# Causal masking of the maximum tiles: from TensorE products to a VectorE add-and-maximum

**Profiler page.** One profiled execution on the slowest core, in us unless ns is written; L12 is line 12 of the kernel. 1 busy time (PEld: TensorE's weight loads), 2 busy tenths in 40 slices (PEclk: granted clock), 3 DMA queues, 4 the chain that ended last, 5 costly groups with the idle time before them and its releaser, 6 DMA issues. The chain is left out here.

```text
span 2736.8 us, 51134 instructions
## 1 busy us (share of the span) xinstructions
PE 2495.9 (91%) x15360; PEld 1589.8 (58%) x15361; DVE 1395.3 (51%) x2587; ACT 1026.9 (38%) x2089; POOL 872.8 (32%) x1532
## 2 busy tenths in 40 slices
PE   2999989999999989998999999999999999918998
PEld 2654665457554765466545755476547654606887
DVE  2565345633654356534563455436653565336665
ACT  2245314451345224531445134522453245314333
POOL 2223232323223232322232322323232321234665
PEclk9999999999999999998999999999999999959999
DMA  8522143314431242314231443134321421044443
GB/s 293 142 75 77 61 144 90 101 55 124 117 86 63 76 150 75 103 45 143 80 100 55 126 115 94 63 89 141 82 87 56 141 76 54 24 159 155 151 151 119
DMA packets 131024, 283.03 MB, mean 103 GB/s; under 512 B 33026, under 2 KB 42242, under 8 KB 128452
## 3 DMA queue, kind: packets, MB, share of 16 engines
q1 hardware_dynamic: 100920, 208.62, 25.4%
q0 software_dynamic: 28304, 70.64, 8.7%
q10 hardware_dynamic: 1536, 0.53, 0.1%
HBM read 133.04 MB, written 47.53 MB: 66 GB/s over the span
## 5 line engine op out<-in xcount | busy, mean ns | idle before, releaser
L700 ACT ACTIVATE probs<-score 128x512 f32<-128x512 f32 (+3 forms) x1216 | 566.8, 493 | 602.7 <-PE score L1006 588.3
L753 DVE TENSOR_REDUCE tile_max<-maxp 128x1 f32<-128x512 f32 (+3 forms) x784 | 499.6, 658 | 326.4 <-PE maxp L995 237.3
L945 PE MATMUL proj<-xt,w_qk 128*128 128x512 f32 x1536 | 455.1, 411 | 60.6 <-DMA w_qk<-w_qk_parts 49.3
L571 POOL TENSOR_SCALAR_AFFINE_SELECT probs<-probs 128x256 f32<-128x256 f32 x512 | 214.6, 421 | 876.7 <-ACT probs L700 874.8
L1006 PE MATMUL score<-q_stack,k_stack 97*128 97x512 f32 (+2 forms) x1216 | 452.1, 397 | 20.0 <-ACT probs L700 19.9
L991 PE MATMUL maxp<-k_stack,q_stack 96*128 96x512 f32 (+2 forms) x1024 | 367.4, 390 | 13.2 <-DVE tile_max L753 8.9
L945 PEld LDWEIGHTS proj<-xt,w_qk 128*128 128x128 f32 x1536 | 290.8, 196 | 114.5 <-DMA w_qk<-w_qk_parts 49.0
L1026 PE MATMUL y_ps<-probs,v 128*32 128x512 f32 (+3 forms) x3072 | 330.8, 503 | 2.1 <-DVE rows L776 1.7
L1026 PE MATMUL den_ps<-probs,ones_f 128*32 128x512 f32 (+3 forms) x3072 | 321.5, 490 | 0.0
L1006 PEld LDWEIGHTS score<-q_stack,k_stack 97*128 97x128 f32 x1216 | 231.1, 194 | 113.6 <-ACT probs L700 74.2
L991 PEld LDWEIGHTS maxp<-k_stack,q_stack 96*128 96x128 f32 x1024 | 201.6, 197 | 127.3 <-DVE tile_max L753 67.3
(11 more groups left out here) (147 smaller groups left out, 2890.8 us busy)
## 6 DMA issues: line engine op xcount, KB each, us to landing
w_qk<-w_qk_parts SPq DMA_DIRECT2D x64, 512.0 KB, 3.5
q_stack<-w_vo_parts SPq DMA_DIRECT2D x16, 2048.0 KB, 8.7
q_stack<-parts SPq DMA_DIRECT2D x512, 64.0 KB
k_stack<-parts SPq DMA_DIRECT2D x512, 64.0 KB
got<-dispatched SPq DMA_DIRECT2D x75, 257.0 KB, 2.6
xt_raw<-x_t SPq DMA_DIRECT2D x32, 512.0 KB, 4.1
q_stack<-parts POOLq DMA_DIRECT2D x256, 64.0 KB, 2.2
k_stack<-parts POOLq DMA_DIRECT2D x256, 64.0 KB, 2.2
```

Of the source, the lines that this page charges most:

```text
L571: nc.gpsimd.affine_select(out=block, in_=block, compare_op=ALU.is_ge, fill=0.0, base=0, pattern=[[0, 2], [1, P]], channel_multiplier=-1)\
L700: nc.scalar.activation(probs[:, 4 * (n % PROBS) + h, c:BANK], score_bank(u, 4 * j + h)[:, c:BANK], ACT.Exp, scale=SCALE).then_inc(exp_done ...
L753: nc.vector.tensor_reduce(tile_max[:, j, heads[0]:heads[-1] + 1, qb], tiles, AX.X, ALU.max)\
L945: mm = nc.tensor.matmul(proj[bank][:, :], w_qk[:, o, ws, k, :], xt[:, xs, k, t * BANK:(t + 1) * BANK], start=c == 0, stop=c == 3 * KT - 1)
```

**Starting point.**

- time, median of 3 runs: 2729.68 us (2727.98 to 2731.58)
- profiled execution: its time, its span: 2738.57 us, 2736.8 us
- granted TensorE clock, mean: 0.959
- TensorE busy, products: 2495.9 us (91%)
- VectorE busy: 1395.3 us (51%)
- ScalarE busy: 1026.9 us (38%)
- GpSimd busy: 872.8 us (32%)

**Reference program.**

```python
Q, K, V = x @ W_Q.T, x @ W_K.T, x @ W_V.T          # split into 16 heads of 32
attn = einsum('bhqd,bhkd->bhqk', Q, K) * scale
attn = where(tril, attn, -inf)
probs = softmax(attn, axis=-1)                      # takes off the largest of each row
y = einsum('bhqk,bhkd->bhqd', probs, V)
x = layernorm(x + y @ W_O.T)
x = layernorm(x + expert[top1](x) * weight)         # router, then one expert for each token
```

**Modification.** The products with the triangle are dropped. The triangle becomes a 512-column mask in SBUF, zero in its first 384 columns. For each head of a diagonal tile VectorE reads the scores and the last `cols` columns of the mask, adds them, writes the sum back into the bank, and accumulates the maximum, in one `tensor_tensor_reduce`. A diagonal tile of four heads so takes four VectorE operations, and one of two heads two, where one `tensor_reduce` served the whole bank. Tiles off the diagonal keep their `tensor_reduce`.

```diff
-        ident_b = sb("ident_b", [P, P], BF16)
-        mask_qk = sb("mask_qk", [P, P], BF16)
+        mask_qk = sb("mask_qk", [P, BANK], BF16)
...
-            link(nc.gpsimd.tensor_copy(ident_b[:, :], ident[:, :]))
             link(nc.gpsimd.affine_select(out=mask_qk[:, :], in_=mask_qk[:, :], compare_op=ALU.is_gt, fill=0.0,
-                                         base=0, pattern=[[1, P]], channel_multiplier=-1))
+                                         base=P - BANK, pattern=[[1, BANK]], channel_multiplier=-1))
...
                 def reduce_tile(u, i):
-                    qb, heads, j, cols, _ = MAX_TILES[i]
-                    tiles = max_bank(u, i)[:, 0:len(heads) * cols].rearrange("p (h c) -> p h c", c=cols)
+                    qb, heads, j, cols, diag = MAX_TILES[i]
+                    bank = max_bank(u, i)
                     dve.wait_ge(max_full.sem, max_full.at(b, MTILES * u + i + 1))
-                    nc.vector.tensor_reduce(tile_max[:, j, heads[0]:heads[-1] + 1, qb], tiles, AX.X, ALU.max)\
-                        .then_inc(max_free.sem, 1)
+                    if diag is None:
+                        nc.vector.tensor_reduce(tile_max[:, j, heads[0]:heads[0] + 1, qb], bank[:, 0:cols], AX.X, ALU.max)\
+                            .then_inc(max_free.sem, 1)
+                        return
+                    hold(dve, held_dve)
+                    for place, h in enumerate(heads):
+                        tile = bank[:, place * cols:(place + 1) * cols]
+                        top = nc.vector.tensor_tensor_reduce(
+                            out=tile, in0=tile, in1=mask_qk[:, BANK - cols:BANK], scale=1.0, scalar=-3.0e38, op0=ALU.add,
+                            op1=ALU.max, accum_out=tile_max[:, j, h:h + 1, qb])
+                    top.then_inc(max_free.sem, 1)
...
-                        if diag is not None:
-                            mm = nc.tensor.matmul(bank[:, place * cols + diag:place * cols + diag + P], ident_b[:, :], mask_qk[:, :],
-                                                  start=False, stop=True, skip_group_check=True)
                     mm.then_inc(max_full.sem, 1)
```

**Predicted.** TensorE was taken to bound units 1 to 3, with openings closer between TensorE and VectorE. Openings give about zero and units 1 to 3 keep 75 us: 2730 - 75 = 2655 us, within 2605 to 2725 us.

**Outcome.** Run time went down by 2.5%.

The changed kernel takes 2661.9 us (median of 8 runs, 2659.54 to 2665.34), the kernel before 2728.83 us in the same comparison: a ratio of 0.9753, 95% interval 0.9738 to 0.9768, some 67 us. The profiled execution took 2672.37 us and spans 2670.6 us.

The account below looks back on a forecast made before the run.

Parts of the forecast that it names:

- The price of a triangle: On TensorE, a triangle product costs about 0.12 us between starts; removing 1,024 saves 123 us.
- VectorE's extra time: In each unit, 32 new operations take 15.7 us against some 14 for 22 reductions; about 3 us more, 90 in all.
- the holds: VectorE's holding of the banks, counted without its own figure in the about 3 us more for a unit.
- The openings give nothing: In batch openings, with unit 0's tiles, VectorE becomes the bound; 31 us of gain against growing waits, about zero.
- The forecast's own row of an opening: Profile row for a batch's opening: TensorE busy 29.98 and VectorE 24.48 of 35 us, each waiting in turn.
- The other units keep 75 of their 92 us: In units 1 to 3, TensorE saves 92 us of triangles and 75 us reach the kernel time.
- The strongest way to the other side: New operation costs some 0.3 us more, banks held 10 us longer a unit; about 2790 us; slower had chance 0.12.

**Why the prediction was right, and where two of its steps missed.**

The main cause: TensorE bounds the stages with maximum tiles, and the change took 1,024 products of 0.12 us from it. With the products dropped and VectorE left as it was, the kernel took 2645.7 us against 2730.3 (84.6 us less); with VectorE's new operation put in and the products kept, 2754.5 us (24 us more). The two add up to 60 us less, the change gave 67. Where the parts of the gain came from was foreseen less well than their sum.

In what follows the opening of a batch holds the maximum tiles of unit 0, and three stretches behind it, each ending with the transpose of a unit's row maxima, those of units 1 to 3.

1. *The price of a triangle* (forecast 0.12 us, read from the starts in the timeline, not from its recorded 0.23 us) was right. Score products of 256 columns start 0.120 us apart once the triangles are gone; from triangle to triangle it was 0.246 us (medians at full clock). At 0.123 us the 1,024 triangles come to 126 us.

2. *VectorE's extra time* (forecast 3 us a unit, 90 us in all) was somewhat high: the page shows 55.7 us more (1395.3 to 1451.0), and by the starts of its operations some 2.3 us a unit, 74 us in all. The forecast's own rows gave 1.7 us a unit (15.7 less 14); the rest of its 3 us was for the holds, which no row prices. The rate was right, about 1 ns a column: from start to start an operation of 128 columns takes 0.25 us and one of 512 takes 0.65, so (0.65 - 0.25)/384 = 1.04 ns for a column and 0.12 us fixed; a plain reduction (0.60 at 512 columns, 0.47 at 384) has 0.07 us fixed at that rate. The Trainium skill, "Vector Engine (DVE) Microarchitecture Reference", section 5.2, puts built-in operations at 1.04 ns a column and about 75 ns each after overlap; the reductions here agree. The new operation is dearer by 0.05 us, and the trace shows what it has more: each one is followed by a read of the accumulator (1,024 instructions of 140 ns, most of it overlapped). That an operation which writes out its accumulator is two instructions also stands in the Trainium skill, "VectorE: DVE Perf Modes", section "Two Vector instructions with no wait between them"; the trace agrees.

3. *The openings give nothing* (forecast: they become VectorE's, 31 us of gain lost to growing waits) missed: they gave 18 us of the 66 by which the two traces differ. With the products dropped and VectorE left as it was, the mean opening went from 32.79 to 29.25 us, 28 us over the eight batches; VectorE's new operation took 10 us of this back (30.54 us). The forecast holds in the first batch, where the opening ran at a granted clock of 0.99 and 1.00 and went from 26.04 to 27.08 us, VectorE busy for 24.89 and 26.31 us of it. In the other seven batches the opening had part of its time at the lower of TensorE's two levels, 1.2 GHz: means from 0.85 to 0.95 before. There TensorE was the busier of the two engines, neither filled the opening, and a triangle cost more: in one such stretch of the kernel before, 0.45 us from triangle to triangle, and 0.21 us between two score products of the changed kernel at that level, so 0.24 us for a triangle. One such opening before and after:

```profile
367.92:403.43 35.51, 29.38 (x128) 19.87 (x126) 25.23 (x44) 2.39 (x4) 13.25 (x20) 0.86 0.48 148
```

```profile
361.94:392.67 30.73, 24.71 (x95) 15.76 (x94) 26.39 (x86) 2.39 (x4) 13.14 (x20) 0.93 0.55 170
```

VectorE did become the busier engine, as forecast, and the opening still got shorter by 4.8 us. The forecast's own row of an opening had the clock, 0.85, and the sum used the price at full clock. Most of the gain in the openings goes with the clock: the time lost to it there (the sum of length times one less the granted clock) was 29 us before and 15 after, while in the next stretch it went from 13.5 to 21 us; over the openings and the three stretches it hardly moved, 54.6 to 49.5 us. Why it moved between them was not tried.

4. *The other units keep 75 of their 92 us* missed on the other side: they kept 49 us (16.3, 17.7 and 15.2 in the three stretches). The row that showed TensorE busy for 58.84 of 60 us lies, by the transposes at 1346.77 and 1399.15 us, over unit 1's scores with unit 2's maximum tiles, and not over unit 0's as its heading says; over unit 0's scores TensorE was busy for 57.17 of 60 us at a clock of 0.97. What was left out is that TensorE, once faster, runs into the next thing in line. That waits for VectorE's banks would take the rest was right in part only: their rows grew from 128.1 to 191.2 us, but before the products themselves, without the weight loads, from 19.9 to 21.8 us. With VectorE left as it was, 41 of the 126 us were already missing, and the longer new operation took some 18 more.

Of the 41 us, one part is shown in the second of the three stretches. Without any triangles, at full clock and with a wait of 0.17 us for a transfer into the Q stack, it took 48.9 to 49.1 us in four batches against 52.4, up to 3.4 of the 3.9 us of its products; in three batches in which TensorE waited 1.6 to 1.9 us for this transfer, and part of the stretch then ran at the lower clock, it took 51.9 to 52.2 us. In the changed kernel this wait was 1.0 to 1.6 us in seven batches, where the kernel before had 0.18 us. How much of the 41 us goes to VectorE's return of the banks stays open: with its reductions cut to a quarter of the columns, dropping the products was worth 99.2 us (2706.0 to 2606.8) instead of 84.6 us, 15 us more, but this is not clear of the noise, and up to 9 us of it can be the granted clock.

The two misses of size, 18 us too little in the openings and 26 too much in the units, nearly cancel: 75 us forecast, 67 measured. The total of 2655 us was closer than its parts, and that was luck.

5. *The strongest way to the other side* (the new operation dearer by 0.3 us) did not happen: it is dearer by 0.05 us than a reduction of its width. The 2790 us given for that case do not follow from its terms: 10 us more in each of 32 units are some 320 us, and less the 123 us of products that is some 2925 us if every stage waits for it.

**What to carry to other kernels.**

Price a short product by the distance between starts with and without it, and then ask of each stage, at the clock that its row shows, which engine or transfer is next in line; a saving on the bounding engine is worth its full price only until the next wait, and here two thirds of what TensorE saved in products came through before VectorE's own cost, half after it. Waits that stand before a weight load are not all lost time, and taking them away can leave the idle time under another name: with shorter reductions 90 of the 128 us of waits for VectorE went, 67 us came back as idle time without a releaser, and the kernel got 28 us faster. When work moves from a bound engine to one that holds its buffers, look at where the second engine already runs nearly without a break: with the longer operation put in and the products kept, the first opening, where VectorE is busy for 26.55 of 27.32 us, took 1.3 us more, and a stage in which VectorE was busy for 34 of 52 us took no longer.

**What the runs showed of the hardware that was not expected.**

- A score product of 256 columns with its own weights follows the one before after 0.12 us, although its weight load is recorded with 186 ns or more: the load lies under the product ahead. A triangle of 128 columns between two score products cost as much time (0.126 us) as a score product of 256 columns (0.120 us).
- VectorE's operation that adds, writes the sum back to PSUM and accumulates a maximum costs only 0.05 us more than a plain reduction of the same width, 0.65 against 0.60 us at 512 columns.
